# A fused sequence model: the order of turns, projections and values inside the attention's pairs of units

## The chip, the cores and the metric

The kernel runs on one core of one Trainium2 chip. The metric is the device time of one execution in microseconds; a version is timed in several executions and the median is taken. The profile is that of one execution, recorded by the hardware profiler. The engines are TensorE (PE, with its weight loads listed apart as PEld), VectorE (DVE), ScalarE (ACT), GpSimd (POOL) and SyncE (SP).

## The reference

The model is four layers over 16 sequences of 512 tokens with 128 channels, each added to the stream `x`: a state-space layer, a small layer of 8 experts, an attention layer, and a layer of 48 experts whose tokens are chosen by score. The change touches the attention alone. With `xn` the normalised stream:

```
qkv = xn @ w_qkv                      # 16 heads of 64
sim = (q * 64 ** -0.5) @ k.T          # 512 x 512 per head and sequence
attn = softmax(sim)
out = concat_heads(attn @ v) @ w_out
x = x + out
```

After it the rows are normalised again, and their scores for the 48 experts (`logits`) are computed from them in the same loop. All of this is in 32-bit floats.

## The kernel before

`program` runs four stages one after the other: `mamba_and_experts`, `attention`, `choose_tokens`, `chosen_experts`. The order inside `attention` is written out by hand, engine by engine, and the engines meet only by semaphores.

A sequence is cut into 8 pairs of heads (`j`) and each pair into 4 tiles of 128 queries (`t`): 32 units `g = 4 j + t`, each of 128 queries, 512 keys and 2 heads. For a unit:

- TensorE, `score`: both heads against all keys, 64-row operands, into `s_ps` (two buffers).
- VectorE, `maxes`: the negated maximum of each row of both heads.
- ScalarE, `exps`: one exp for each head, which also sums the row, into `probs` (four buffers).
- VectorE, `invert`: the reciprocal of the sums.
- GpSimd, `even`: probabilities times reciprocal, one instruction for each head (line 1035).
- TensorE, `turn`: eight transposes, four for each head, into `pt_ps` (one buffer, one half for each head), with one signal `turned` at the end.
- `turn_half` on ScalarE (head 0) and on VectorE (head 1): the copy out of `pt_ps` into `probs_t` (four buffers).
- TensorE, `weigh`: values times probabilities, 64-column operands, into `o_ps`; `o_copy` on ScalarE takes it out once per pair of heads.

Units are handled two at a time. At an even `g` TensorE does `score(g+2)`, `score(g+3)`, `turn(g)`, `misc(g)`, `weigh(g-2)`, `weigh(g-1)`; at the odd one that follows, `turn` and `misc`. `misc` holds what shares the buffer `m_ps`: the projections of a later pair of heads (keys at `g % 4 == 0`, values at 1, queries at 3), and for the sequence before its output projection (unit 2), the turn of its normalised rows (unit 6) and its logits (unit 10), and for the sequence after the turn of its normalised input (unit 26). A projection waits until the one before it has left `m_ps`; the query projection after a flip waits for that flip's copy on ScalarE (`row_flip`, `norm_flip`).

VectorE takes `maxes` of two units together at an even `g` and `invert` of two units together at the odd `g`; ScalarE does at an even `g` one exp, `turn_half`, and then three exps. `v` holds the values of two pairs of heads. The sequences 1 to 14 are passes of a hardware loop (`Fori`) on every engine; the first and the last are written out. The x rows, the choice of tokens and the weights' loads are not touched.

Of the kernel before, what the change touches and what calls it, by code (L numbers as in the profile page):

```python
# [889 lines left out]
def attention(nc, c, w, loaded, x_all, logits_all, NB):  # L890
# [4 lines left out]
    with ExitStack() as ctx:  # L895
# [28 lines left out]
        k_t = sb("k_t", [P, 2, SEQ])  # L924
        v = sb("v", [P, 2, TPB, P])
        neg_max = sb("neg_max", [P, 2, 2])
# [14 lines left out]
        v_prepared = sem("v_prepared")  # L941
        v_go = sem("v_go")
        g_step = sem("g_step")
        pool_go = sem("pool_go")
        stats_made = sem("stats_made")
# [20 lines left out]
        evened = sem("evened")  # L966
        turned = sem("turned")
        turn_out_act = sem("turn_out_act")
# [21 lines left out]
        AT_ROW_STATS, AT_ROW_NORM = 3, 5  # L990
        AT_NORM = {14: 0, 16: 1, 18: 2, 20: 3, 22: 4}

# [19 lines left out]
        def _(pool):  # L1012
# [17 lines left out]
            def even(i, g):  # L1030

                pool.wait_ge(inverted, i * NU + g + 1)
                pool.sem_inc(pool_go, 1)
                for h in range(2):
                    pool.tensor_scalar(probs[:, g % 4, h, :], probs[:, g % 4, h, :], inv[:, g % 4, h:h + 1], None,  # L1035
                                       ALU.mult).then_inc(evened, 1)
# [23 lines left out]
        def _(act):  # L1060
# [14 lines left out]
            def turn_half(i, g, first):  # L1075
                act.wait_ge(turned, i * NU + g + 1)
                act.wait_ge(summed, i * NU + g - 3) if not first or g >= 4 else None
                act.activation(probs_t[:, g % 4, 0, :, :], pt_ps[:, 0, :, :], ACT.Copy).then_inc(turn_out_act, 1)  # L1078
# [11 lines left out]
            def sequence(i, first, more):  # L1090
                for g in range(NU):
                    if g % 2 == 0 and (more or g + 2 < NU):
                        exps(i, g + 2, 0)
                        turn_half(i, g, first)
                        exps(i, g + 2, 1)
                        exps(i, g + 3, 0)
                        exps(i, g + 3, 1)
                    else:
                        turn_half(i, g, first)
                    if g % 4 == 1:  # L1100
                        if g > 1:
                            o_copy(i, g // 4 - 1)
                        elif not first:
                            o_copy(i - 1, NPAIR - 1)
                    if g == AT_ROW_FLIP and not first:
                        row_flip(i - 1)
                    if g == AT_FLIP and more:
                        norm_flip(i + 1)

            norm_flip(0)  # L1110
# [11 lines left out]
        def _(dve):  # L1122
# [7 lines left out]
            def bn_stats(n, made):  # L1130
                dve.sem_inc(v_go, 1)
                for t in range(TPB):
                    ins = dve.bn_stats(stats[:, t, :], tiles(n)[:, t, :])
                ins.then_inc(made, 1)

            def bn_aggr(n, made, sums_made):
                dve.wait_ge(made, n + 1)
                dve.sem_inc(v_go, 1)
                for t in range(TPB):
                    ins = dve.bn_aggr(moments[:, t, :], stats[:, t, :])  # L1140
                ins.then_inc(sums_made, 1)
# [38 lines left out]
            def v_copy(n, j, first=False):  # L1180
                dve.wait_ge(v_made, n * NPAIR + j + 1)
                dve.wait_ge(summed, n * NU + 4 * j - 4) if not first or j >= 2 else None
                dve.tensor_copy(v[:, j % 2, :, :].rearrange("p k d -> p (k d)"), m_ps[:, :]).then_inc(v_out, 1)

# [9 lines left out]
            def turn_half(i, g, first):  # L1194
                dve.wait_ge(turned, i * NU + g + 1)
                dve.wait_ge(summed, i * NU + g - 3) if not first or g >= 4 else None
                dve.tensor_copy(probs_t[:, g % 4, 1, :, :], pt_ps[:, 1, :, :]).then_inc(turn_out_dve, 1)  # L1197
# [25 lines left out]
            def sequence(i, first, more):  # L1223
                for g in range(NU):
                    ahead = more or g + 2 < NU
                    if g % 2 == 0 and ahead:
                        maxes(i, g + 2)
                        maxes(i, g + 3)
                    if g % 2 == 1 and ahead:
                        invert(i, g + 1)  # L1230
                        invert(i, g + 2)
                    turn_half(i, g, first)

                    if g % 4 == 3:
                        j = g // 4 + 2
                        if j < NPAIR:
                            q_copy(i, j, first)
                        elif more:
                            q_copy(i + 1, j - NPAIR)
# [12 lines left out]
                    if not first:  # L1252
                        residual(i - 1) if g == AT_PROJECT else None
                        row_stat(i - 1) if g == AT_ROW_STATS else None
                        row_norm(i - 1) if g == AT_ROW_NORM else None
                        logit_copy(i - 1) if g == AT_LOGITS else None
                    if more and g in AT_NORM:
# [23 lines left out]
        def _(pe):  # L1281
# [42 lines left out]

            def turn(i, g, first):
                pe.wait_ge(evened, 2 * (i * NU + g) + 2)
                if not first or g:
                    pe.wait_ge(turn_out_act, i * NU + g)
                    pe.wait_ge(turn_out_dve, i * NU + g)
                for h in range(2):  # L1330
                    for kt in range(TPB):
                        ins = pe.transpose(pt_ps[:, h, kt, :], probs[:, g % 4, h, kt * P:(kt + 1) * P], ident[:, :])  # L1332
                ins.then_inc(turned, 1)

            def weigh(i, g, first):
                j, t = g // 4, g % 4
                pe.wait_ge(turn_out_act, i * NU + g + 1)
                pe.wait_ge(turn_out_dve, i * NU + g + 1)
                if t == 0:
                    pe.wait_ge(v_out, i * NPAIR + j + 1)  # L1340
                    pe.wait_ge(o_out, i * NPAIR + j) if not first or j else None
                for kt in range(TPB):
                    for h in range(2):
                        ins = pe.matmul(o_ps[h * DH:(h + 1) * DH, t * P:(t + 1) * P],  # L1344
                                        v[:, j % 2, kt, h * DH:(h + 1) * DH], probs_t[:, g % 4, h, kt, :],
                                        start=kt == 0, stop=kt == TPB - 1, skip_group_check=True)
                ins.then_inc(summed, 1)
# [22 lines left out]
            def misc(i, g, first, more):  # L1370
                if g % 4 == 3:
                    j = g // 4 + 2
# [37 lines left out]
            def sequence(i, first, more):  # L1410

                for g in range(NU):
# [6 lines left out]
                    misc(i, g, first, more)  # L1419
                    for behind in (g - 2, g - 1) if g % 2 == 0 else ():  # L1420
                        if behind >= 0:
# [663 lines left out]
```

## Time and profile before

| | |
|---|---|
| median of 3 runs | 4124.58 us (4118.24 to 4126.75) |
| the profiled execution | 4124.87 us, its span 4123.1 us |
| PE busy | 3268.9 us (79%) |
| PEld busy | 2337.0 us (57%) |
| DVE busy | 2810.7 us (68%) |
| ACT busy | 2198.4 us (53%) |
| POOL busy | 2732.4 us (66%) |
| granted TensorE clock, mean over the span | 0.914 |

Busy time is the sum of an engine's instructions, without those that only wait, signal or issue. In a view in order of time each line is a run of alike instructions: its start, its length, and in brackets how long the engine stood idle before it and what ended that. In a view of waits the numbers are microseconds in all, times, and the longest. The span holds all four stages, and the attention lies between about 1274 and 3320 us.

### The profile page before, as it was taken

To read this page: it belongs to the slowest core of one execution; us is meant where nothing else is said; L and a number is where in the kernel's file an instruction comes from. 1 tells how busy PE (TensorE), PEld (TensorE's weight loads), DVE (VectorE), ACT (ScalarE), POOL (GpSimd) and SP (SyncE) were. 2 spreads that over 40 slices of the span, in tenths; PEclk is the share of its full clock that TensorE was granted. 3 is DMA by queue.
4 is the path that set the end of the run, shared out by engine and by line. 5 is a ranking of instruction groups with operands and counts; after the bars stand their busy time and mean duration, and the time that the engine had idled before them with its cause. 6 is when DMAs were issued, how large, how long until landed. Compare 5 with 4: busy or idle time off the path is not lost. (4 is left out here: it accounts for less than half of the span.)

```text
span 4123.1 us, 70892 instructions
## 1 busy us (share of the span) xinstructions
PE 3268.9 (79%) x24535; PEld 2337.0 (57%) x24535; DVE 2810.7 (68%) x4003; ACT 2198.4 (53%) x4178; POOL 2732.4 (66%) x1790
## 2 busy tenths in 40 slices
PE   3778788787878999999999999999999920155463
PEld 1334334343345877777777777777777720145452
DVE  5888888888874666666676666666667668882121
ACT  6788788787853555555555555555555500042231
POOL 4767767767664888778787778877788710005665
PEclk8999999999998999999999999999999965587786
DMA  3000000010000000000000000000000000005452
GB/s 116 31 24 33 26 32 30 21 36 26 31 11 15 4 5 7 7 7 4 5 7 7 7 4 8 5 7 7 7 4 5 7 6 0 0 1 110 93 93 34
DMA packets 92240, 91.22 MB, mean 22 GB/s; under 512 B 34416, under 2 KB 73072, under 8 KB 91888
## 3 DMA queue, kind: packets, MB, share of 16 engines
q1 hardware_dynamic: 73584, 72.87, 5.9%
q0 software_dynamic: 18432, 14.95, 2.6%
q8 instruction: 190, 3.11, 0.3%
q14 instruction: 34, 0.28, 0.0%
HBM read 71.28 MB, written 16.52 MB: 21 GB/s over the span
## 5 line engine op out<-in xcount | busy, mean ns | idle before, releaser
L1035 POOL TENSOR_SCALAR b_probs<-b_probs,b_inv 128x512 f32<-128x512 f32 x1024 | 1583.6, 1564 | 395.4 <-DVE b_inv L1192 393.7
L1071 ACT ACTIVATE b_probs<-b_s_ps,b_neg_max 128x512 f32<-128x512 f32 x1024 | 694.3, 692 | 672.4 <-DVE b_neg_max L1187 672.4
L339 POOL TENSOR_TENSOR choice_place<-a_h,a_c_row 128x1024 f32<-128x1024 f32 x256 | 545.8, 2137 | 253.5 <-DVE a_h L682 247.1
L1187 DVE TENSOR_REDUCE b_neg_max<-b_s_ps 128x2 f32<-128x1024 f32 x512 | 602.6, 1218 | 105.5 <-PE b_s_ps L1320 105.5
L682 DVE TENSOR_TENSOR_SCAN a_h<-logits_all,a_drive 128x1024 f32<-128x1024 f32 x256 | 585.4, 2287 | 32.8
L778 PE MATMUL a_y_ps<-choice_place,a_ident_f 128*128 128x512 f32 x1024 | 530.6, 643 | 58.1 <-POOL choice_place L339 43.7
L1332 PE MATMUL b_pt_ps<-attention_ident,b_probs 128*128 128x128 f32 x4096 | 559.4, 280 | 7.3 <-POOL b_probs L1035 7.1
L1320 PE MATMUL b_s_ps<-b_k_t,b_q_t 64*128 64x256 f32 x4096 | 513.7, 390 | 20.3 <-issue 18.3
L1332 PEld LDWEIGHTS b_pt_ps<-attention_ident,b_probs 128*128 128x128 f32 x4096 | 438.7, 141 | 138.5 <-issue 113.1
L1344 PEld LDWEIGHTS b_o_ps<-b_probs_t,b_v 128*64 128x64 f32 x8192 | 443.1, 137 | 115.0 <-ACT b_probs_t L1078 84.1
L1344 PE MATMUL b_o_ps<-b_probs_t,b_v 128*64 128x128 f32 x8192 | 505.0, 276 | 0.0
L1320 PEld LDWEIGHTS b_s_ps<-b_k_t,b_q_t 64*128 64x128 f32 x4096 | 376.4, 187 | 168.3 <-issue 116.2
L1197 DVE COPY b_probs_t<-b_pt_ps 128x512 f32<-128x512 f32 x512 | 351.3, 686 | 172.9 <-PE b_pt_ps L1332 167.5
L1078 ACT ACTIVATE b_probs_t<-b_pt_ps 128x512 f32<-128x512 f32 x512 | 303.9, 593 | 290.3 <-PE b_pt_ps L1332 288.4
L1810 POOL DMA_INDIRECT d_xg<-token_rows,d_idx_in x96 | 93.1, 970 | 390.5 <-DVE d_idx_in L1931 361.0
L677 DVE TENSOR_TENSOR a_drive<-a_du,a_b_ps 128x1024 f32<-128x1024 f32 x256 | 313.5, 1225 | 28.5 <-PE a_b_ps L771 6.5
L778 PEld LDWEIGHTS a_y_ps<-choice_place,a_ident_f 128*128 128x128 f32 x1024 | 191.0, 199 | 246.7 <-issue 150.3
L1192 DVE RECIPROCAL b_inv<-b_sums 128x2 f32<-128x2 f32 x512 | 85.0, 168 | 229.7 <-ACT b_probs L1071 229.7
L1824 POOL DMA_INDIRECT out<-d_yw,d_idx_out x96 | 151.3, 1576 | 125.0 <-DMA out<-d_yw,d_idx_out 60.3
L1071 ACT ACTIVATION_READ_ACCUMULATOR b_probs<-b_s_ps,b_neg_max 128x1 f32 x1024 | 214.7, 210 | 0.0
L771 PE MATMUL a_b_ps<-a_proj,a_pick_b 128*128 128x512 bf16 x256 | 102.3, 400 | 137.7 <-DVE a_drive L677 137.6
L480 ACT ACTIVATE logits_all<-a_delta,a_a_neg 128x512 f32<-128x512 bf16 x256 | 183.5, 717 | 27.4 <-DVE a_h L682 21.0
(250 smaller groups left out, 4753.0 us busy)
## 6 DMA issues: line engine op xcount, KB each, us to landing
a_c_row<-a_c_rows SPq DMA_DIRECT2D x64, 512.0 KB, 3.8
d_w<-in_e_w SPq DMA_DIRECT2D x48, 256.0 KB, 3.0
token_rows<-b_xl SPq DMA_DIRECT2D x16, 352.0 KB, 3.5
out<-x_all SPq DMA_DIRECT2D x16, 256.0 KB, 2.3
d_w<-in_e_w SPq DMA_DIRECT2D x48, 64.0 KB, 3.0
d_b<-in_e_b SPq DMA_DIRECT2D x48, 64.0 KB, 3.7
d_xg<-token_rows,d_idx_in POOLq DMA_INDIRECT x96
out<-d_yw,d_idx_out POOLq DMA_INDIRECT x96
```

The source lines that it names most:

```text
L339: pool.tensor_tensor(hc[:, n % 2, :, :], h[:, n % 4, :, :], c_row[:, n, :].unsqueeze(1).to_broadcast([P, 2, SEQ]), ALU.mult).then_inc(hc_m ...
L677: dve.tensor_tensor(drive[:, :, :], du[:, par, :, :], b_ps[:, :].unsqueeze(1).to_broadcast([P, 2, SEQ]), ALU.mult).then_inc(drove, 1)
L682: dve.tensor_tensor_scan(h[:, n % 4, :, :].rearrange("p a b -> p (a b)"), decay[:, n % 4, :, :].rearrange("p a b -> p (a b)"), drive[:, :, ...
L778: ins = pe.matmul(y_ps[:, k, :], ident_f[:, :], hc[:, n % 2, k, :], start=n == 0, stop=n == NST - 1)
L1035: pool.tensor_scalar(probs[:, g % 4, h, :], probs[:, g % 4, h, :], inv[:, g % 4, h:h + 1], None, ALU.mult).then_inc(evened, 1)
L1071: ins = act.activation(probs[:, g % 4, h, :], s_ps[:, g % 2, h, :], ACT.Exp, bias=neg_max[:, g % 2, h:h + 1], accum_out=sums[:, g % 2, h:h ...
L1078: act.activation(probs_t[:, g % 4, 0, :, :], pt_ps[:, 0, :, :], ACT.Copy).then_inc(turn_out_act, 1)
L1187: dve.tensor_reduce(neg_max[:, g % 2, :], s_ps[:, g % 2, :, :], AX.X, ALU.max, negate=True).then_inc(maxed, 1)
L1197: dve.tensor_copy(probs_t[:, g % 4, 1, :, :], pt_ps[:, 1, :, :]).then_inc(turn_out_dve, 1)
L1320: ins = pe.matmul(s_ps[:, g % 2, h, cols], q_t[own_rows, j % 2, t * P:(t + 1) * P], k_t[own_rows, j % 2, cols], start=half == 0, stop=half ...
L1332: ins = pe.transpose(pt_ps[:, h, kt, :], probs[:, g % 4, h, kt * P:(kt + 1) * P], ident[:, :])
L1344: ins = pe.matmul(o_ps[h * DH:(h + 1) * DH, t * P:(t + 1) * P], v[:, j % 2, kt, h * DH:(h + 1) * DH], probs_t[:, g % 4, h, kt, :], start=k ...
```

## The change

TensorE now does both turns of two units before the values: `score` twice, `turn(g)`, `misc(g)`, `turn(g+1)`, `misc(g+1)`, and then `weigh(g-2)` and `weigh(g-1)`. A turn signals after each head (`turned_first`, `turned_second`) and waits for GpSimd's head and for the copy of each half apart. ScalarE and VectorE take one unit at a time: ScalarE `turn_half(g)`, exp, (flip), exp; VectorE `maxes(g+2)`, `turn_half(g)`, copies of projections, `invert(g+2)`. The query projection moves from `g % 4 == 3` to `g % 4 == 2` where the slot is free (units 14, 18, 22 and 30), `o_copy` moves from `g % 4 == 1` to 2 and stands ahead of the unit's other work, the norm steps move on by one unit, `v` is four deep and waits accordingly, and the semaphores `v_go` and `pool_go` become one.

```diff
-        v = sb("v", [P, 2, TPB, P])
+        v = sb("v", [P, 4, TPB, P])
-        AT_NORM = {14: 0, 16: 1, 18: 2, 20: 3, 22: 4}
+        AT_Q = [4 * k + (3 if 4 * k + 2 in (AT_PROJECT, AT_ROW_FLIP, AT_LOGITS, AT_FLIP) else 2) for k in range(NPAIR)]
+        AT_NORM = {15: 0, 17: 1, 19: 2, 21: 3, 23: 4}
...
             def turn_half(i, g, first):
-                act.wait_ge(turned, i * NU + g + 1)
+                act.wait_ge(turned_first, i * NU + g + 1)
...
                 for g in range(NU):
-                    if g % 2 == 0 and (more or g + 2 < NU):
-                        exps(i, g + 2, 0)
-                        turn_half(i, g, first)
-                        exps(i, g + 2, 1)
-                        exps(i, g + 3, 0)
-                        exps(i, g + 3, 1)
-                    else:
-                        turn_half(i, g, first)
-                    if g % 4 == 1:
-                        if g > 1:
+                    if g % 4 == 2:
+                        if g > 2:
                             o_copy(i, g // 4 - 1)
                         elif not first:
                             o_copy(i - 1, NPAIR - 1)
+                    turn_half(i, g, first)
+                    ahead = more or g + 2 < NU
+                    exps(i, g + 2, 0) if ahead else None
                     if g == AT_ROW_FLIP and not first:
                         row_flip(i - 1)
                     if g == AT_FLIP and more:
                         norm_flip(i + 1)
+                    exps(i, g + 2, 1) if ahead else None
...
-                dve.wait_ge(summed, n * NU + 4 * j - 4) if not first or j >= 2 else None
-                dve.tensor_copy(v[:, j % 2, :, :].rearrange("p k d -> p (k d)"), m_ps[:, :]).then_inc(v_out, 1)
+                dve.wait_ge(summed, n * NU + 4 * j - 8) if not first or j >= 3 else None
+                dve.tensor_copy(v[:, j % 4, :, :].rearrange("p k d -> p (k d)"), m_ps[:, :]).then_inc(v_out, 1)
...
                     ahead = more or g + 2 < NU
-                    if g % 2 == 0 and ahead:
-                        maxes(i, g + 2)
-                        maxes(i, g + 3)
-                    if g % 2 == 1 and ahead:
-                        invert(i, g + 1)
-                        invert(i, g + 2)
+                    maxes(i, g + 2) if ahead else None
                     turn_half(i, g, first)
-                    if g % 4 == 3:
+                    if g in AT_Q:
...
                     if not first:
                         residual(i - 1) if g == AT_PROJECT else None
+                        logit_copy(i - 1) if g == AT_LOGITS else None
+                    invert(i, g + 2) if ahead else None
+                    if not first:
                         row_stat(i - 1) if g == AT_ROW_STATS else None
                         row_norm(i - 1) if g == AT_ROW_NORM else None
-                        logit_copy(i - 1) if g == AT_LOGITS else None
...
             def turn(i, g, first):
+                pe.wait_ge(evened, 2 * (i * NU + g) + 1)
+                pe.wait_ge(turn_out_act, i * NU + g) if not first or g else None
+                for kt in range(TPB):
+                    ins = pe.transpose(pt_ps[:, 0, kt, :], probs[:, g % 4, 0, kt * P:(kt + 1) * P], ident[:, :])
+                ins.then_inc(turned_first, 1)
                 pe.wait_ge(evened, 2 * (i * NU + g) + 2)
-                if not first or g:
-                    pe.wait_ge(turn_out_act, i * NU + g)
-                    pe.wait_ge(turn_out_dve, i * NU + g)
-                for h in range(2):
-                    for kt in range(TPB):
-                        ins = pe.transpose(pt_ps[:, h, kt, :], probs[:, g % 4, h, kt * P:(kt + 1) * P], ident[:, :])
-                ins.then_inc(turned, 1)
+                pe.wait_ge(turn_out_dve, i * NU + g) if not first or g else None
+                for kt in range(TPB):
+                    ins = pe.transpose(pt_ps[:, 1, kt, :], probs[:, g % 4, 1, kt * P:(kt + 1) * P], ident[:, :])
+                ins.then_inc(turned_second, 1)
...
-                    for behind in (g - 2, g - 1) if g % 2 == 0 else ():
+                    for behind in (g - 3, g - 2) if g % 2 == 1 else ():
```

## Rows read from the trace of the kernel before

**Rows 1.** Windows, one loop pass: length, busy of each engine, clock, DMA share, GB/s.
```profile
1418.38:1545.36 126.98, 124.36 (x1202) 99.36 (x1201) 85.12 (x154) 66.81 (x171) 102.38 (x70) 1.00 0.02 7
```

**Rows 2.** Waits of TensorE over the whole span: us in all, times, longest.
```profile
PE b_s_ps L1320 <- issue: 18.3, 13, 1.6
...
PE b_m_ps L1295 <- ACT b_xl_t L1088: 13.6, 15, 0.9
...
PE b_pt_ps L1332 <- POOL b_probs L1035: 7.1, 17, 2.0
```

**Rows 3.** The page's groups, values on TensorE: busy us, mean ns of one.
```profile
L1344 PE MATMUL b_o_ps<-b_probs_t,b_v 128*64 128x128 f32 x8192 | 505.0, 276 | 0.0
```

**Rows 4.** Order of time, TensorE, from unit 20's keys on: start, length, instructions.
```profile
1492.48 1.02 PE L1300 MATMUL b_m_ps<-b_xn_t,attention_w_k 128*128 128x512 f32 x2
1493.44 1.97 PE L1344 MATMUL b_o_ps<-b_probs_t,b_v 128*64 128x128 f32 x32
1495.34 1.09 PE L1332 MATMUL b_pt_ps<-attention_ident,b_probs 128*128 128x128 f32 x8
1496.27 1.06 PE L1306 MATMUL b_m_ps<-attention_w_v,b_xn_t 128*128 128x128 f32 x8
1497.25 2.00 PE L1320 MATMUL b_s_ps<-b_k_t,b_q_t 64*128 64x256 f32 x16
1499.18 1.09 PE L1332 MATMUL b_pt_ps<-attention_ident,b_probs 128*128 128x128 f32 x8
1500.20 1.97 PE L1344 MATMUL b_o_ps<-b_probs_t,b_v 128*64 128x128 f32 x32
1502.10 1.09 PE L1332 MATMUL b_pt_ps<-attention_ident,b_probs 128*128 128x128 f32 x8
1503.03 1.02 PE L1295 MATMUL b_m_ps<-b_xn_t,attention_w_q 128*128 128x512 f32 x2
1503.98 0.49 PE L1320 MATMUL b_s_ps<-b_k_t,b_q_t 64*128 64x256 f32 x2
```

**Rows 5.** Order of time, the row flip and the loop's jump back.
```profile
1443.66 0.62 ACT L1088 ACTIVATE b_xl_t<-b_m_ps 128x512 f32<-128x512 f32 x1
...
1444.33 1.13 PE L1295 MATMUL b_m_ps<-b_xn_t,attention_w_q 128*128 128x512 f32 x2 [0.91 <-ACT b_xl_t L1088]
...
1532.41 1.02 PE L1295 MATMUL b_m_ps<-b_xn_t,attention_w_q 128*128 128x512 f32 x2
...
1534.88 2.00 PE L1320 MATMUL b_s_ps<-b_k_t,b_q_t 64*128 64x256 f32 x16 [1.44 <-issue]
```

**Rows 6.** Order of time, the other engines, same units as rows 4.
```profile
1496.47 0.60 ACT L1078 ACTIVATE b_probs_t<-b_pt_ps 128x512 f32<-128x512 f32 x1 [1.13 <-PE b_pt_ps L1332]
1496.47 0.69 DVE L1197 COPY b_probs_t<-b_pt_ps 128x512 f32<-128x512 f32 x1 [0.93 <-PE b_pt_ps L1332]
...
1498.43 2.35 DVE L1187 TENSOR_REDUCE b_neg_max<-b_s_ps 128x2 f32<-128x1024 f32 x2 [0.38 <-PE b_s_ps L1320]
1499.69 0.69 ACT L1071 ACTIVATE b_probs<-b_s_ps,b_neg_max 128x512 f32<-128x512 f32 x1 [2.14 <-DVE b_neg_max L1187]
...
1500.37 0.58 ACT L1078 ACTIVATE b_probs_t<-b_pt_ps 128x512 f32<-128x512 f32 x1
...
1500.85 0.69 ACT L1071 ACTIVATE b_probs<-b_s_ps,b_neg_max 128x512 f32<-128x512 f32 x1
...
1501.51 0.69 ACT L1071 ACTIVATE b_probs<-b_s_ps,b_neg_max 128x512 f32<-128x512 f32 x1
...
1502.33 0.16 DVE L1192 RECIPROCAL b_inv<-b_sums 128x2 f32<-128x2 f32 x1
1502.68 4.64 POOL L1035 TENSOR_SCALAR b_probs<-b_probs,b_inv 128x512 f32<-128x512 f32 x3 [1.38 <-DVE b_inv L1192]
...
1502.99 0.17 DVE L1192 RECIPROCAL b_inv<-b_sums 128x2 f32<-128x2 f32 x1 [0.51 <-ACT b_probs L1071]
1504.09 0.69 DVE L1174 TENSOR_SCALAR b_q_t<-b_m_ps 128x512 f32<-128x512 f32 x1 [0.17 <-PE b_m_ps L1295]
```

More of the change, by code:

```diff
@@ L941, in attention @@
         v_prepared = sem("v_prepared")
-        v_go = sem("v_go")
         g_step = sem("g_step")
-        pool_go = sem("pool_go")
+        go = sem("go")
         stats_made = sem("stats_made")
@@ L966, in attention @@
         evened = sem("evened")
-        turned = sem("turned")
+        turned_first = sem("turned_first")
+        turned_second = sem("turned_second")
         turn_out_act = sem("turn_out_act")
@@ L1032, in even @@
                 pool.wait_ge(inverted, i * NU + g + 1)
-                pool.sem_inc(pool_go, 1)
+                pool.sem_inc(go, 1)
                 for h in range(2):
@@ L1130, in bn_stats @@
             def bn_stats(n, made):
-                dve.sem_inc(v_go, 1)
+                dve.sem_inc(go, 1)
                 for t in range(TPB):
@@ L1137, in bn_aggr @@
                 dve.wait_ge(made, n + 1)
-                dve.sem_inc(v_go, 1)
+                dve.sem_inc(go, 1)
                 for t in range(TPB):
@@ L1194, in turn_half @@
             def turn_half(i, g, first):
-                dve.wait_ge(turned, i * NU + g + 1)
+                dve.wait_ge(turned_second, i * NU + g + 1)
                 dve.wait_ge(summed, i * NU + g - 3) if not first or g >= 4 else None
@@ L1344, in weigh @@
                         ins = pe.matmul(o_ps[h * DH:(h + 1) * DH, t * P:(t + 1) * P],
-                                        v[:, j % 2, kt, h * DH:(h + 1) * DH], probs_t[:, g % 4, h, kt, :],
+                                        v[:, j % 4, kt, h * DH:(h + 1) * DH], probs_t[:, g % 4, h, kt, :],
                                         start=kt == 0, stop=kt == TPB - 1, skip_group_check=True)
@@ L1370, in misc @@
             def misc(i, g, first, more):
-                if g % 4 == 3:
+                if g in AT_Q:
                     j = g // 4 + 2
```

## The prediction

> **What bounds the kernel now.** I read the page first (which engine is full, and where), then the windows of one pass of the attention loop, then the waits of TensorE, then the order of time of one stretch, first TensorE alone and then the others.
>
> The change touches only the attention, which runs from about 1274 to 3320 us of the span, 16 sequences of about 127 us. In one pass TensorE is busy 124.36 of 126.98 us with its clock granted in full [rows 1]. VectorE has 85, ScalarE 67 and GpSimd 102 us. So TensorE sets the pace, and only two things can be gained: its idle 2.6 us per pass, and gaps inside what counts as busy.
>
> The idle part [rows 2], over the whole stage: 18.3 us "issue" before the scores in 13 places (1.4 each), 13.6 us before a query projection in 15 places, waiting for ScalarE's row flip (0.9 each), and 7.1 us before turns, waiting for GpSimd. The 13 are the loop's 13 jumps back: Q starts at 1532.41 and the next scores at 1534.88, 2.47 us later where 0.95 is usual [rows 4, 5], so a jump costs 1.51.
>
> The gaps [rows 4]. Call the blocks S (scores of two units), T (turn of one unit), K, V, Q (projections), W (values of two units). From start to start: S to T 1.93, K to W 0.96, W to T 1.90, T to V 0.93, V to S 0.98, T to Q 0.93, T to W 1.02, Q to S 0.95. T takes 0.93 when V or Q follows and 1.02 when W does: going from full-array work (128*128) to a tiled form costs 0.10. W is 32 matmuls in 1.97 us, the last lasting 0.28 [rows 3, 4]: (1.97 - 0.28)/31 = 0.0545 apart, 32 of them 1.745; leaving W for T costs 0.155. S: (2.00 - 0.49)/14 = 0.108 apart, 16 are 1.72; leaving S costs 0.21. Each pair of units has four such changes of form: S-full-W-full-S.
>
> **The change part by part.**
>
> (1) The new order is S T X T Y W, with X and Y projections or nothing: S-full-W-S. Gone are leaving W for T (0.155) and entering S from full (0.10); new is W straight into S, which the trace of before never shows. Bounds: 0 from the steps inside a block, which lose nothing, to 0.155 + 0.10 = 0.255 if leaving and entering add up. I take 0.155, the row of leaving W, because what is left behind is the same block. K or Q followed by T is taken at 0.86, that is 0.96 less the 0.10 of entering (T followed by V or Q shows no cost between full forms). Saved: 0.10 per pair less rounding, 16 pairs: -1.5 us per pass; the ends are +0.1 (0.255) and -4 (0).
>
> The Trainium skill (TensorEngine Tiling (Array Packing), Key Properties) says that changing the tiling mode drains the array. W and S are different forms, so by that rule W to S costs a drain; the rows agree that each of the three kinds of change costs something. By it the zero end is unlikely; without it the same 0.155 stands.
>
> (2) The extra waits in the middle of a turn. W already has two waits in its middle and S one, and their matmuls lie 0.0545 and 0.108 apart all through, so a wait that is already met costs nothing: 0, at most 0.05 for 32 turns, 1.6 per pass. I take 0.
>
> (3) Two turns now follow each other with only X between, and there is one buffer for turned probabilities. The copies start 1.13 after a full T starts [rows 6]; with ScalarE's head signalled after half a block I estimate 1.13 - 0.46 = 0.67. ScalarE's copy is over at 0.67 + 0.60, the next T starts at 0.93 + 0.86 = 1.79. VectorE's: 1.13 + 0.69 = 1.82, needed at 1.79 + 0.46 = 2.25. Covered. With the short X of four transposes (0.46) the first is needed at 1.39, still covered. With no X (units 2, 6, 10 of the first sequence, where these slots are empty) about 0.45 late each: once, +1.4 us.
>
> (4) The chain for the unit after next, with VectorE and ScalarE now taking one unit at a time. I count from the start of S. max(g+2) starts at 1.18 [rows 4, 6]; ScalarE's copy of T(g) at 1.93 + 0.67 = 2.60; its first exp at +0.48, 3.08 (the max allows 1.18 + 1.26 = 2.44); the reciprocal 1.48 behind that (1501.51, 1502.99), 4.56; GpSimd +0.35, 4.91. It works 1.545 per head: even(g+2) to 8.0. max(g+3) now stands behind that reciprocal: 4.73; exp 5.99; reciprocal 7.47; GpSimd is free at 8.0 and ends even(g+3) at 11.1; +0.05 to TensorE (as from ScalarE's row flip to Q, 1444.28 to 1444.33 [rows 5]), 11.15. Who waits: the second half of T(g+3), and all of TensorE's queue behind it. With the new lengths a K-V cycle is 1.93 + 0.93 + 0.86 + 0.93 + 0.99 + 1.90 = 7.54 and a Q cycle 1.93 + 0.93 + 0.86 + 1.02 + 1.90 = 6.64. That half is due at 1.93 + 0.93 + 0.86 + 0.46 = 4.18 of the next cycle: 11.72 after a K-V cycle (no stall), 10.82 after a Q cycle: 0.34 late. Before, W stood ahead of the second T and gave 1.9 us more of cover. This holds behind the plain Q cycles of units 14, 18 and 22: +1.0. Behind the cycles of units 2 and 10 the long X (output projection, logits) covers it; behind 30 the jump back does; behind 6 and 26 the flip on ScalarE puts the chain 0.48 later but the cycle is longer too: 0.05 each. Sum +1.1, bounds 0 and 3 (rival A).
>
> The same chain makes S(g+3) wait for exp(g+1): free at 7.50, due at 6.64 + 0.86 = 7.50. Nothing to spare, no stall counted.
>
> (5) Row flip. Before, it stood behind four exps; Q waited 0.91 and cost about 1.15 in all. Now it stands behind one exp: starts at 3.74, ends at 4.36, Q due at 1.93 + 0.93 + 0.46 + 0.93 = 4.25, so 0.16 late plus about 0.1 for the restart that the Q rows show (1.06 for 0.95): -0.9 per pass. The norm flip before unit 27's Q cost 0.2 and costs 0.25 now. GpSimd's one late turn per pass (0.35) is gone: W no longer hides it, but it is counted in (4): -0.35.
>
> (6) K to V: k_copy starts 1.06 after K as for Q (1503.03, 1504.09), 2.86 + 1.06 = 3.92, ends 4.61; V is due at 4.65. Covered by 0.04. Were it 0.2 late, +1.6 per pass. The values four deep remove v_copy's wait for W, which is now later; cost 0. The merged semaphores of VectorE and GpSimd: 0. The norm steps one unit later: 0, GpSimd's two small steps fall into its idle time before 4.91, one of them over it by 0.5, in a K-V cycle with 0.6 to spare.
>
> (7) The jump back. The last block is now W (32 short matmuls), not Q (2 long ones). Low end 1.51 as now. If what counts is the time from the start of the last matmul to S, 2.47 - 0.43 = 2.04 now, it is 2.04 less the usual 0.05 + 0.155, 1.8. I take +0.25.
>
> **Sum per pass:** -1.5 + 1.1 - 0.9 + 0.05 - 0.35 + 0.25 = -1.35. 14 passes: -19. The last sequence, without a jump: -1.5, and +1 for W(28, 29), which before filled a wait for GpSimd at the end (my estimate, half of the 1.97 of a W). The first has no flips: -1.5 - 0.35 + 2.2 (six or seven plain Q cycles) + 1.4 = about +2. Together about -17. The profiled execution took 4124.87 us (span 4123.1 and 1.8 around it), the median of the runs shown 4124.58, the same within 0.01%. Forecast 4108 us.
>
> **The rivals.**
>
> A, slower. The chain of (4) is longer than I count: the half signal doesn't start ScalarE earlier than 1.13 after T. Then the chain is 0.46 later in every cycle that follows a Q cycle without cover, five per pass, +2.3, and the short X of units 6 and 26 no longer covers the copy (1.13 + 0.60 + 0.05 against 1.39): +0.8. Net +1.75 per pass, +28 with the ends: 4153 us. It decides from about 0.25 us of extra chain. For it: S(g+3) has nothing to spare. Against: each step has a row and GpSimd still idles 2 us in 14. Chance 0.15.
>
> B. W to S costs the full 0.255: -1.35 + 1.7 = +0.35 per pass, +7: 4132 us. For it: leaving S and entering S both cost. Against: one drain may serve both. Chance 0.13.
>
> C. The jump back costs more. If TensorE's control runs ahead of the array by a number of instructions, short ones give less cover: before, T and Q behind the last W were 20 instructions with their loads and lasted 1.88 us; now the last 20 are ten matmuls of W with their loads, 0.55 us. The jump is met 1.33 us later, 1.05 over my 0.25, 13 times, +14: 4122 us, no change. For it: the rows call the 1.4 us "issue", not a wait. Against: they don't show where the control stands. The Trainium skill (TensorE: Matmul & The Clock Gate, the table at its head) gives TensorE a queue 64 deep; by it the last 64 were Q, T and 44 of W and its loads, 3.1 us, and are now W alone, 1.9 us, which comes to 1.2 and nearly the same; no run here shows the 64. Chance 0.14.
>
> D. W to S is free: -2 per pass more, since a part is lost to the stalls of (4): 4076 us. Chance 0.12.
>
> **How the numbers follow.** Forecast's own case 0.46, nearly all of it below 4116. What a measurement of this kernel can tell from no change is 0.2%, 8 us. Faster: 0.42 + 0.12 = 0.54. Within 0.2%: C, the rest of the forecast's case, half of B: 0.24. Slower: A and the other half of B: 0.22. Range: from half way to D, 4084, to beyond B, 4138; the forecast's own is 4095 to 4118.
>
> **What would show it.** Right: S starts 1.90 after W, T 0.86 after K, TensorE waits for GpSimd some 0.3 us in the middle of the turns of units 17, 21 and 25 (three times a pass), Q of unit 7 waits under 0.3 for the row flip, a pass takes 125.6 us. Wrong: a pass over 127 us, waits of TensorE on exps before scores (A), 2.0 us from W to S (B), a jump of 2.5 or more (C).

## The result, and the profile after

The changed kernel takes 4158.84 us (median of 4 runs, 4152.25 to 4164.11) against 4122.69 (4118.24 to 4126.75): ratio 1.0087, 95% interval 1.0066 to 1.0108. It is 36 us slower, where 4108 (4084 to 4138) was forecast. The profiled execution took 4152.25 us, its span is 4150.5, that is 27.4 more than before; the sums below are made against that.

The waits of TensorE in the changed kernel (us in all, times, longest) answer to [rows 2]:

```profile
PE b_s_ps L1314 <- issue: 36.2, 13, 2.9
...
PE b_pt_ps L1328 <- POOL b_probs L1036: 19.0, 56, 0.9
```

The wait for the row flip (13.6 us, 0.9 each) has gone from the list, and waits for GpSimd in the middle of a turn have come, as forecast. But the idle time at the loop's 13 jumps back has doubled, from 18.3 to 36.2 us. What the reader should look at next is the order of time around one jump, TensorE alone (start, length, instructions):

```profile
1786.36 1.97 PE L1340 MATMUL b_o_ps<-b_probs_t,b_v 128*64 128x128 f32 x32
1791.06 3.64 PE L1314 MATMUL b_s_ps<-b_k_t,b_q_t 64*128 64x256 f32 x16 [2.73 <-issue]
1794.62 0.66 PE L1323 MATMUL b_pt_ps<-attention_ident,b_probs 128*128 128x128 f32 x4
```

From W to S it takes 4.70 us where 1.90 is usual: a gap of 2.80, against 1.51 before [rows 5]. And then the 16 matmuls of S last 3.56 us instead of 1.93. Windows of this block, and of the same block behind another jump (length, busy PE, PEld, DVE, ACT, POOL, clock, DMA share, GB/s), say why:

```profile
1791.06:1794.62 3.56, 3.56 (x16) 2.58 (x17) 1.23 (x1) 0.00 (x0) 1.75 (x2) 0.53 0.02 5
1663.21:1665.14 1.93, 1.93 (x17) 1.50 (x17) 0.76 (x1) 0.00 (x0) 1.76 (x2) 1.00 0.03 8
```

The granted clock is 0.53 in the one and 1.00 in the other: behind the idle stretch TensorE ran at the lower of its levels, 1.2 GHz. That shows as busy time, not as idle. Three passes of the loop, by windows; the second kept its clock behind the jump, the third has no jump:

```profile
1673.72:1803.20 129.48, 125.78 (x1202) 101.05 (x1201) 86.24 (x153) 67.97 (x171) 102.39 (x70) 0.99 0.02 6
1545.86:1673.72 127.86, 124.17 (x1203) 99.98 (x1201) 86.25 (x153) 67.98 (x171) 102.26 (x70) 1.00 0.02 6
3097.11:3222.49 125.38, 124.12 (x1203) 99.83 (x1201) 86.21 (x153) 68.06 (x171) 102.81 (x70) 1.00 0.02 6
```

Eleven of the 13 passes with a jump are like the first. Without its jump (127.86 - 2.79) a pass takes 125.07 us, against 126.98 - 1.51 = 125.47 before [rows 1]: the new order itself is 0.4 us faster in such a pass, but only 0.1 in the pass without a jump (125.38). The account over the stage: 17.9 us more idle at the jumps, about 19 for the clock (11 passes of 1.7), 13 times 0.4 to 0.5 less for the order, is about +30.5 for the 13 passes, as the starts of the output projections show (1680.8 us from the first to the fourteenth, against 1650.4); +2.9 in the first sequence, +2.0 in the last. The stages before and after, in which nothing was changed, came out 8 us shorter in this execution, and that makes 27.4.

The repeating part, a K-V cycle and a Q cycle in full (each from one S to the next, and named for the projections in it), answers to [rows 4]:

```profile
1601.51 2.00 PE L1314 MATMUL b_s_ps<-b_k_t,b_q_t 64*128 64x256 f32 x16
1603.44 0.66 PE L1323 MATMUL b_pt_ps<-attention_ident,b_probs 128*128 128x128 f32 x4
...
1604.37 1.02 PE L1294 MATMUL b_m_ps<-b_xn_t,attention_w_k 128*128 128x512 f32 x2
1605.23 0.60 PE L1323 MATMUL b_pt_ps<-attention_ident,b_probs 128*128 128x128 f32 x4
1606.13 0.66 PE L1328 MATMUL b_pt_ps<-attention_ident,b_probs 128*128 128x128 f32 x4 [0.30 <-POOL b_probs L1036]
1606.62 1.06 PE L1300 MATMUL b_m_ps<-attention_w_v,b_xn_t 128*128 128x128 f32 x8
1607.61 1.97 PE L1340 MATMUL b_o_ps<-b_probs_t,b_v 128*64 128x128 f32 x32
1609.51 2.00 PE L1314 MATMUL b_s_ps<-b_k_t,b_q_t 64*128 64x256 f32 x16
...
1614.19 1.97 PE L1340 MATMUL b_o_ps<-b_probs_t,b_v 128*64 128x128 f32 x32
1616.09 2.00 PE L1314 MATMUL b_s_ps<-b_k_t,b_q_t 64*128 64x256 f32 x16
```

W to S takes 1.90 (1607.61 to 1609.51), K to T 0.86; the Q cycle takes 6.58 (1609.51 to 1616.09; 6.64 forecast) and the K-V cycle behind a Q cycle 8.00 (1601.51 to 1609.51; 7.88 forecast), with TensorE waiting for GpSimd in the middle of the turn of unit 17.

### The profile page after: what moved, and what is told of

It reads as the page before. It is cut to its first block and busy times, and to the rows that moved or that the text cites. A ratio compares the mean times of both kernels' runs of the same rounds, so it can differ in the third digit from the quotient of the medians.

```text
span 4150.5 us, 71850 instructions
## 1 busy us (share of the span) xinstructions
PE 3276.1 (79%) x24535; PEld 2353.2 (57%) x24535; DVE 2824.6 (68%) x4003; ACT 2217.0 (53%) x4178; POOL 2732.9 (66%) x1790
## 5 line engine op out<-in xcount | busy, mean ns | idle before, releaser
L1184 DVE TENSOR_REDUCE b_neg_max<-b_s_ps 128x2 f32<-128x1024 f32 x512 | 625.0, 1221 | 214.1 <-PE b_s_ps L1314 214.1
L1314 PE MATMUL b_s_ps<-b_k_t,b_q_t 64*128 64x256 f32 x4096 | 527.2, 398 | 37.8 <-issue 36.2
L1323 PEld LDWEIGHTS b_pt_ps<-attention_ident,b_probs 128*128 128x128 f32 x2048 | 233.4, 142 | 196.1 <-issue 145.1
L1328 PE MATMUL b_pt_ps<-attention_ident,b_probs 128*128 128x128 f32 x2048 | 314.8, 277 | 19.0 <-POOL b_probs L1036 19.0
L1323 PE MATMUL b_pt_ps<-attention_ident,b_probs 128*128 128x128 f32 x2048 | 325.3, 282 | 2.6 <-ACT b_probs_t L1079 1.7
L1328 PEld LDWEIGHTS b_pt_ps<-attention_ident,b_probs 128*128 128x128 f32 x2048 | 235.7, 142 | 42.5 <-POOL b_probs L1036 38.8
L1072 ACT ACTIVATION_READ_ACCUMULATOR b_probs<-b_s_ps,b_neg_max 128x1 f32 x1024 | 205.5, 201 | 0.0
```

Of the source, the lines that this page charges most:

```text
L1072: ins = act.activation(probs[:, g % 4, h, :], s_ps[:, g % 2, h, :], ACT.Exp, bias=neg_max[:, g % 2, h:h + 1], accum_out=sums[:, g % 2, h:h ...
L1184: dve.tensor_reduce(neg_max[:, g % 2, :], s_ps[:, g % 2, :, :], AX.X, ALU.max, negate=True).then_inc(maxed, 1)
L1314: ins = pe.matmul(s_ps[:, g % 2, h, cols], q_t[own_rows, j % 2, t * P:(t + 1) * P], k_t[own_rows, j % 2, cols], start=half == 0, stop=half ...
L1323: ins = pe.transpose(pt_ps[:, 0, kt, :], probs[:, g % 4, 0, kt * P:(kt + 1) * P], ident[:, :])
L1328: ins = pe.transpose(pt_ps[:, 1, kt, :], probs[:, g % 4, 1, kt * P:(kt + 1) * P], ident[:, :])
```

## The experiments

**Theory J:** the loss sits at the jump, because W is now the block ahead of it; the order itself is no slower. **Rival O:** the order is slower. "Behind" a block means after it on TensorE, and the gap is TensorE's idle time at a jump. Later two more came up: **L**, the layout of the code decides, and **H**, a wait that is met late ahead of the jump decides.

### The loop written out, both orders

```diff
-            with pe.Fori(1, NB - 1) as i:
+            for i in range(1, NB - 1):
                 sequence(i, False, True)
```

The changed kernel: 

> The changed kernel with TensorE's loop over the sequences 1 to 14 written out, so that TensorE never jumps; the other engines keep their loops. Theory J: no gap and no half clock: 13 times 4.5 less, about 4100 us. Rival O: 4140 or more. Should fetching 14 times the code stall TensorE, that would show as idle time spread over the passes.

The kernel before: 

> The kernel before with TensorE's loop written out in the same way. Its jump cost 1.51 us, 13 times: about 4103 us. Against the changed kernel written out, this gives the worth of the new order without any jump: theory J expects them within 6 us, the new order ahead by 0.4 us per pass (125.1 against 125.5 in the passes without a jump).

Measured: the changed one 4108.80 us (ratio to the kernel before 0.9967, 0.9955 to 0.9979), the one before 4096.53 (0.9941, 0.9927 to 0.9954). One pass of the changed order, then one of the old, by windows:

```profile
1547.66:1673.06 125.40, 124.13 (x1203) 99.79 (x1201) 86.32 (x153) 68.06 (x171) 102.42 (x70) 1.00 0.02 6
```

```profile
1538.64:1664.12 125.48, 124.30 (x1203) 99.33 (x1202) 85.19 (x154) 66.88 (x171) 102.37 (x70) 1.00 0.02 6
```

Every pass of either is like this to 0.02 us, with no "issue" ahead of S, and the code written out 14 times costs nothing that shows. Taking TensorE's jumps out gives 50 us in the changed kernel and 26 in the one before. In the 13 passes themselves it is 50.6 (1680.8 to 1630.2) and 19.1 us (1650.4 to 1631.2), and there the 30.4 us by which the changed kernel was slower are gone: the jumps are where the loss sits. Most of what the 26 has beyond 19.1 lies in the stages outside the attention. In the profiled executions of all the kernels here without added instructions these stages take between 2062 and 2073 us, though nothing was changed in them, so that some 10 us of a difference between two kernels can come from there. In a pass the orders differ by 0.08 us, not by the 0.4 of the looped passes, as the gap behind the jump had given GpSimd time and hidden one of the turns' waits. All in all the two written-out kernels are 12 us apart. Of the 13.3 us between their two profiled executions, 2.5 lie in the first sequence and 1.5 in the last, -1.1 in the passes, and 10.4 in the stages before and after the attention, in which the two don't differ; the cause of those is open. Rival O falls as a cause of 36 us, but the new order is not ahead either.

### W last in the old order

```diff
-                    for behind in (g - 2, g - 1) if g % 2 == 0 else ():
+                    behinds = (g - 2, g - 1) if g % 2 == 0 else ()
+                    if more and g == NU - 2:
+                        behinds = ()
+                    if more and g == NU - 1:
+                        behinds = (NU - 4, NU - 3)
+                    for behind in behinds:
```

> The kernel before, with one thing changed: in the last pair of units of a pass the values of units 28 and 29 come after the turn of 31 and the query projection, so that W is the last block ahead of the jump. Theory J: idle 2.8 instead of 1.4 us and scores at half clock in most passes, 3.0 us more per jump, and about 0.5 us for the two turns that now adjoin: 13 times 3.5, about 4168 us. Rival O: only the 0.5 us and the 1.3 that the trace of the changed kernel shows as idle at most, 4129 to 4146 us.

Measured: 4203.79 us (1.019, 1.0173 to 1.0207), 36 more than the 4168 expected; the profiled execution took 4186.40. TensorE at one jump, and its waits ahead of S over the span:

```profile
1790.89 1.06 PE L1332 MATMUL b_pt_ps<-attention_ident,b_probs 128*128 128x128 f32 x8 [1.26 <-DVE b_probs_t L1197]
1791.79 1.02 PE L1295 MATMUL b_m_ps<-b_xn_t,attention_w_q 128*128 128x512 f32 x2
1792.75 1.97 PE L1344 MATMUL b_o_ps<-b_probs_t,b_v 128*64 128x128 f32 x32
1798.38 2.73 PE L1320 MATMUL b_s_ps<-b_k_t,b_q_t 64*128 64x256 f32 x16 [3.66 <-issue]
1801.04 1.97 PE L1332 MATMUL b_pt_ps<-attention_ident,b_probs 128*128 128x128 f32 x8
...
PE b_s_ps L1320 <- issue: 45.4, 13, 3.9
```

One block moved in one of 16 pairs, and the mean idle time per jump is 3.5 us (45.4 in 13) instead of 1.4. Here the second turn waits too (1.26 us, no block between it and the first), and S and T behind the jump run partly at the lower clock. The sign and the place are J's; the size is larger, and the next experiment shows what it goes with.

### The jump behind the turn of unit 31

```diff
+                if not first:
+                    weigh(i - 1, NU - 4, False)
+                    weigh(i - 1, NU - 3, False)
                 for g in range(NU):
...
-                    for behind in (g - 3, g - 2) if g % 2 == 1 else ():
+                    for behind in (g - 3, g - 2) if g % 2 == 1 and (g < NU - 1 or not more) else ():
```

> The changed kernel, but the values of units 28 and 29 are done at the head of the next pass instead of as its last block, so that the jump back stands behind the turn of unit 31. Theory J (the whole loss sits at the jump: 2.8 us idle plus scores at half clock, because W is many short instructions): the last instructions now are turns, Q and scores. If the control's lead is about 10 matmuls with loads (3.35 us in all, less 0.93 + 0.86 of cover), the gap is about 1.5 us, the clock stays up, some 3 us less per pass, 13 passes: about 4119 us. If the lead is about 32 matmuls with loads (4.6 us in all, cover 4.3), the gap is 0.3: about 4104 us. Rival O (the order of turns and values is itself slower, the jump only part of it): at most 1.3 us per pass come back, 4142 us or more.

Measured: 4217.82 us (1.0231, 1.0217 to 1.0245). Both of J's sizes fell. Rival O's 4142 or more is met, but it too had the kernel no slower than the changed one, and this is 59 us slower:

```profile
1528.22 0.60 PE L1328 MATMUL b_pt_ps<-attention_ident,b_probs 128*128 128x128 f32 x4
1533.66 1.53 PE L1340 MATMUL b_o_ps<-b_probs_t,b_v 128*64 128x128 f32 x11 [4.84 <-issue]
1536.70 2.61 PE L1340 MATMUL b_o_ps<-b_probs_t,b_v 128*64 128x128 f32 x21 [1.51 <-issue]
```

There are now two stops per jump: 4.84 us ahead of W, and 1.51 in the middle of W, behind 11 matmuls. The program has no wait there (those of W stand ahead of the 16 matmuls of each unit), which points to instructions that hadn't arrived. So I read the transfers that bring them in the trace (the queue "instruction", 16 KB each). Their times are those of the trace. How well its DMA stamps line up with the engines' isn't measured here, but the stores of the rows for the experts fit: in them the first packet starts 0.9 us after the issue, and the last one ends 0.6 ahead of the semaphore.

| kernel | ahead of the jump | gap, mean | transfers just ahead | the last one starts, against the end of the block | work starts after its end |
|---|---|---|---|---|---|
| before | Q | 1.41 | 1 | 1.3 us ahead | 1.6 |
| changed | W | 2.78 | 2, about 1.6 apart | 0.1 ahead | 1.5 |
| before, W last | W | 3.49 | 2 in 11 of 13, 0.1 to 1.2 apart | 0.1 ahead | 1.6 |
| values after the jump | T | 4.76 | 2, 0.2 to 0.7 apart | 0.5 behind | 2.3 |

A single transfer takes 0.9 to 1.5 us, and one that overlaps another up to 2.5. That is the size that J lacked: with W last in the old order two overlap in most passes, and the two jumps of the 13 with a single one have gaps of 2.77 and 2.34 us, as in the changed kernel. In the kernel of this section a third transfer starts 0.2 to 0.8 us behind the start of W, and W goes on 1.2 to 1.6 us after its end. The page counts 190 transfers before and 14 more in the changed kernel, but only 173 and 175 in the two written out, so a loop spares no transfers. Of the changed kernel's page:

```profile
q8 instruction: 204, 3.34, 0.3%
```

### Moving the code without touching the work

Theory L came from that. Each of these four kernels has instructions added on TensorE ahead of the attention:

```diff
+            for _ in range(64):
+                pe.sem_inc(go, 1)
             norm_turn(0, first=True)
```

> The changed kernel with 64 instructions more on TensorE ahead of the attention's first matmul (increments of a semaphore that nobody waits for); order, waits and work are untouched. Theory L (layout: TensorE's program arrives in pieces of 16 KB; in the changed kernel one more piece is fetched just ahead of the one that the jump needs, because the loop's end lies just behind the place where the next piece in line is asked for): the shift moves that place away from the jump, the gap falls from 2.8 to 1.5-2.0 us, the scores behind it run at full clock: 4122 to 4135 us. Theory J (what counts is that W, short instructions, is the last block): no difference, 4150 to 4162.

> As the one with 64, with 128 instructions more. Theory L: the place lies half a piece ahead of the jump, so its fetch is long over; gap 1.5-2.0, 4122 to 4135 us. Theory J: 4150 to 4162.

> As before with 192 instructions more. Theory L: 4122 to 4135 us, or, should the place fall behind the jump, one fetch less per pass. Theory J: 4150 to 4162.

> The kernel before with 32 such instructions more on TensorE. In its trace the piece in line that follows the loop's last one would be asked for about where the jump already is (fetches lie some 13 us apart, the last one 15 us ahead of the scores behind the jump). Theory L: 32 instructions more put its place just ahead of the jump, two fetches in a row, gap 2.8 and half clock in most passes: about 4160 us with not one matmul moved. Theory J: 4123 as before.

Measured: 4153.87, 4168.48 and 4230.70 us for 64, 128 and 192 in the changed kernel (1.0079, 1.0115 and 1.027), and 4127.08 for 32 in the one before (1.0014, 1.0005 to 1.0024). The additions themselves cost some 0.16 us each: the trace has 11.0, 20.9 and 30.7 us idle ahead of the attention's first matmul, where 8.7 is the wait that was there. The rest comes from the jump, as far as it isn't in the stages outside. With 64 and 128 there is again a single transfer ahead of it, and the gap hardly changes (one jump with 64):

```profile
1797.26 1.97 PE L1340 MATMUL b_o_ps<-b_probs_t,b_v 128*64 128x128 f32 x32
1801.82 3.49 PE L1314 MATMUL b_s_ps<-b_k_t,b_q_t 64*128 64x256 f32 x16 [2.59 <-issue]
```

With 192 two transfers overlap ahead of S, the mean gap is 3.67, and each pass stops a second time. With 32 in the old kernel the second transfer appears as foreseen, but costs 0.3 us a jump, not 1.3. The waits of 192, then those of 32:

```profile
PE b_s_ps L1314 <- issue: 63.4, 26, 3.9
...
PE b_s_ps L1320 <- issue: 21.8, 13, 1.9
```

So L is true as a mechanism (a shift of the code alone moves the time by 57 us between 64 and 192 instructions, taking off what they cost) and false as the cause here: in the changed order the gap behind W is 2.52 and 2.63 in the mean with one transfer and 2.78 with two that don't overlap. Only overlapping ones, as with 192, make it 3.5 or more.

### The jump at other places

The order of work stays; only the point at which TensorE's loop begins is moved. Behind the values of units 28 and 29 in the old order:

```diff
-            with pe.Fori(1, NB - 1) as i:
-                sequence(i, False, True)
+            with pe.Fori(1, NB - 1) as i:
+                units(i - 1, False, True, NU - 1)
+                units(i, False, True, 0, NU - 1)
...
```

`units` does the units from a first one up to a last one, each by its `head` (scores, turn, `misc`) and its `values`; what the loop leaves out stands ahead of it and behind it.

> The kernel before, same order of work, TensorE's loop begun one unit later: the jump back now stands behind the values of units 28 and 29, ahead of the turn of 31. Theory H (held): the jump is met by TensorE's control some 1.9 us plus 22 ns per instruction after the last wait that is met late, and the work behind it starts 1.95 us after that; the gap is what the array's queued work doesn't cover. Here W is the last block as in the changed kernel, but no wait near it is met late (the copies of unit 29's turn are over 3 us before W): gap 1.0 to 2.2, 4117 to 4132 us. Theory J (W as the last block is what costs): gap 2.8 and scores or turns at half clock, 4155 to 4165.

And behind the output projection:

```diff
-            with pe.Fori(1, NB - 1) as i:
-                sequence(i, False, True)
...
+            def upto(i):
+                units(i, False, True, 0, AT_PROJECT)
+                head(i, AT_PROJECT, False, True)
+            def rest(i):
+                values(i, AT_PROJECT, False)
+                units(i, False, True, AT_PROJECT + 1)
...
+            upto(1)
+            with pe.Fori(1, NB - 2) as i:
+                rest(i)
+                upto(i + 1)
+            rest(NB - 2)
...
```

> The changed kernel, same order of work, with the jump moved behind the output projection (64 records of 0.112 us, 7.15 us, and no wait inside): TensorE's loop runs from there to there. Theory H: the control is through with the projection's instructions long before the array, the fetch is hidden, gap 0 to 0.4, no half clock: 4107 to 4114 us (4108.8 with the loop written out). If a jump always costs 1.5 us or more: 4127 or more.

> The kernel before with the jump moved to the same place. Theory H: 4096 to 4103 us (4096.5 with the loop written out). If a jump always costs 1.5 us: 4116 or more.

Measured: behind W 4200.28 us (1.0192, 1.0175 to 1.0209); behind the projection 4128.91 in the changed order (1.0021, 1.0012 to 1.0031) and 4134.40 in the old one (1.0029, 1.0017 to 1.0041; one of its seven executions took 8443.64 us, and nothing on record says why). First the one behind W, then the changed order with the jump behind the projection:

```profile
1796.57 1.97 PE L1344 MATMUL b_o_ps<-b_probs_t,b_v 128*64 128x128 f32 x32
1801.42 0.63 PE L1332 MATMUL b_pt_ps<-attention_ident,b_probs 128*128 128x128 f32 x4 [2.89 <-issue]
1804.10 1.01 PE L1332 MATMUL b_pt_ps<-attention_ident,b_probs 128*128 128x128 f32 x4 [2.04 <-issue]
```

```profile
1803.12 7.31 PE L1349 MATMUL b_m_ps<-attention_w_o,b_o_t 128*128 128x128 f32 x64
1811.98 0.63 PE L1323 MATMUL b_pt_ps<-attention_ident,b_probs 128*128 128x128 f32 x4 [1.55 <-issue]
```

Theory H falls at both places, and no run here bears out its 1.9 us and 22 ns an instruction. Behind W, with no wait met late near it, the gap at this jump is 2.95 (1796.57 to 1801.42 is 4.85, less 1.90), with one transfer. And 7 us of projection without a wait inside hide nothing: the gap is 1.7 in the mean of 12 jumps in the changed order and 1.9 in the old one, and the clock fell at 2 and 3 of the 12. What held is the plain alternative that stood beside H, a jump always costs 1.5 us or more (4127 or more, 4116 or more). Where the transfer starts is telling: 1.1 to 1.4 us ahead of the end of Q, 1.05 ahead of the end of P (the output projection), and about 0.1 ahead of the end of W, in the old order and in the new. The next piece is never asked for long ahead of the array; with the last block that moment moves by 1.2 us.

### The query projection last again, in the changed order

```diff
-                    misc(i, g, first, more)
+                    misc(i, g, first, more) if g < NU - 1 else None
                     for behind in (g - 3, g - 2) if g % 2 == 1 else ():
...
+                    misc(i, g, first, more) if g == NU - 1 else None
```

> The changed kernel with one block moved in the last pair of units of a pass: the query projection comes behind the values instead of between the turns of 30 and 31, so that Q, two long matmuls, is again the last block ahead of the jump. Theory J (the gap follows from the last block: 1.5 behind Q, 1.8 behind P, 2.8 behind W; above some 2.5 us of it the clock falls to its lower level): gap 1.5, no scores at half clock; 1.3 idle and 1.7 of slow scores less, about 0.5 more for the two turns that now adjoin and 0.3 that the wait behind the jump no longer covers; 2.2 us less in 13 passes, about 4128 us. If something else in the changed kernel makes the jump dear: 4150 or more.

Measured: 4142.84 us (1.0051, 1.0033 to 1.0069), 16 us less than the changed kernel, where 31 were expected. The gap is 1.76 in the mean, with two transfers ahead of S, as in the changed kernel. One jump:

```profile
2566.42 3.15 PE L1314 MATMUL b_s_ps<-b_k_t,b_q_t 64*128 64x256 f32 x16 [1.91 <-issue]
```

Even behind 1.91 us the clock fell here, in 3 of 13 passes (129.5 us instead of 127.6), against 11 of 13 in the changed kernel and none of 13 before. The gap expected was 1.5; with 32 added instructions in the old kernel, which also has two transfers and Q last, it is 1.68. That is half of the confirmation: the last block sets most of the gap, and the clock loss is a matter of how often, not of a limit at 2.5 us as I had written.

### The flips alone, on the old order

The old kernel has one weakness that the change mended: the row flip behind four exps. Moved alone (the same four lines go from their place at the end of the unit):

```diff
                         exps(i, g + 2, 1)
+                        if g == AT_ROW_FLIP and not first:
+                            row_flip(i - 1)
+                        if g == AT_FLIP and more:
+                            norm_flip(i + 1)
                         exps(i, g + 3, 0)
```

> As b_jump_P, and on ScalarE the row flip and the norm flip stand behind the second exp of their pair of units instead of behind the fourth. The query projection of unit 7 waited 0.91 us for the flip and cost 1.15: that should go, 1.0 us less in 15 sequences, 4083 to 4090 us, if the two exps that are now 0.5 us later make nothing late.

> The kernel before with TensorE's loop written out, and the row flip and the norm flip on ScalarE behind the second exp of their pair of units. The two single effects measured so far: 26 us for the loop, and 1.4 us in each of 15 sequences for the flips (125.47 to 124.08 us in the passes without a jump). If they add: about 4076 us, ahead of both kernels.

Measured: 4107.38 us with the jump behind the projection (0.9971, 0.9958 to 0.9983), 27 less than without the flips, though not the 4083 to 4090 expected, since the jump there costs 1.9; and 4081.13 us with the loop written out (0.9905, 0.9884 to 0.9926; 4076 expected), faster than both kernels by 42 and 78 us. A pass of the latter:

```profile
1541.98:1666.07 124.09, 123.81 (x1203) 99.28 (x1202) 84.94 (x154) 66.89 (x171) 102.54 (x70) 1.00 0.02 6
```

Against 125.48 that is 1.39 us less, and TensorE is idle for 0.3 us of a pass. The early flips alone are worth more on the old order than the whole change (0.08), which has them too: by the difference, an estimate, the rest of the change costs 1.3 us per pass.

## Why the prediction was wrong

The sign was wrong, and the jump alone turned it: it costs 2.8 us per pass, where all else was to save 1.6. But the forecast gain would not have come without it either. The order saves 0.08 us per pass (125.48 to 125.40 with both loops written out), and the first and the last sequence are 4.9 us longer where 1.5 had been counted.

- **Step 7, the jump back, failed.** I wrote +0.25 us per pass. It is +1.4 of idle time (1.41 to 2.78), and 1.7 of slow scores behind it in 11 of 13 passes, together 2.8 on average, 37 us in the stage. The idle time was mis-sized, and the clock was put at nothing without a reason. Rival C had the idle part right (+1.3, 4122 us), but by luck, for a reason that didn't hold: it counted instructions that give cover, and the experiments show that 7 us of projection give no more cover than two matmuls of Q. Neither it nor the forecast asked what 2.8 us of idle time do to the clock. In the trace of before the clock never fell at a jump, and I took that as given.
- **Step 1 was right.** W to S takes 1.90, K to T 0.86, the Q cycle 6.58 for 6.64. By the Trainium skill (TensorEngine Tiling (Array Packing), Key Properties) a change of tiling mode drains the array; the trace agrees, 0.155 us between W and S. Rivals B and D fall with it. A plain Q cycle is 0.15 shorter than before (6.73 to 6.58).
- **Step 2 was right.** The matmuls of a turn lie as close as before across the wait in its middle: S to K takes 2.86 us (1601.51 to 1604.37), which is the 1.93 and 0.93 of the two blocks.
- **Step 4 was right in its mechanism and too small.** The stalls come behind the plain Q cycles, in the second half of the turns of units 17, 21 and 25; each costs 0.46 instead of 0.34 (8.00 for 7.54). With the loop written out there is a fourth in each pass, which the gap at the jump had hidden. Rival A falls: ScalarE's copy starts on the first head's signal (0.69 us after the turn, 0.67 estimated), and no S waits for an exp inside the loop.
- **Step 5 was right.** The cycle with the row flip takes 7.38 us, where its terms (1.93 + 0.93 + 0.46 + 0.93 + 0.96 + 1.90, and 0.26 late) make 7.37; the long wait is gone.
- **Step 6 missed.** k_copy is late by 0.1, not early by 0.04, in five cycles (7.65 for 7.54), and that eats what step 1 saves there, as such a cycle took 7.63 before; and unit 3's query projection, behind the residual, waits 0.2. With the larger stalls of step 4 that is the 1.2 us per pass by which the order gave 0.4 and not 1.6.
- **Step 3 was right** inside the loop, where no turn waits for a copy, and near for the first sequence, where turns adjoin: it came out 2.9 us longer, 2 had been counted.
- **The last sequence** was to gain 0.5 us and lost 2.0: TensorE waits for GpSimd 3.6 us in it, against 2.0 before.

What stays open is why the next piece of instructions is asked for later behind W. W has 64 instructions (32 matmuls and their loads) in 1.9 us, the densest block, and the control may simply be no faster than the array there; no run separates that from the block's form. That the work waits for the transfer is read from the stamps, and no run changed the transfer alone. Nor was a kernel tried that keeps its clock behind every gap of 2.8 us: the clock's share (19 us) is read from the two jumps of 13 that kept it.

## What to carry to other kernels

A hardware loop's jump back is an edge of the schedule: look which block stands ahead of it and which behind, and price it with the clock that may fall in the gap, not only with its idle time. When a reordering of a saturated engine saves tenths of a microsecond per step, write the loop out in both versions first; that separates the order from the edge, and here it was worth more than the reordering. And split a change that bundles several moves: one part of it, the early flips, was worth 1.39 us per pass alone, and the whole 0.08.

## What the runs showed of the hardware

- TensorE stood idle at a loop's jump back for 1.4 to 1.8 us in the mean behind Q, 1.7 to 2.0 behind a projection of 7 us, 2.5 to 2.8 behind W (3.5 to 3.7 where two transfers of instructions overlapped), and 4.8 behind a turn. Written out, the same work had no such stop, and 13 passes took 1631.2 instead of 1650.4 us.
- The work behind a jump started 1.5 to 2.5 us after the end of the last 16 KB transfer of instructions ahead of it (by the trace's stamps), and in three kernels a second stop of 1.0 to 2.6 us followed a few matmuls on, which ended 1.2 to 1.6 us after the next transfer did. Shifting the code by 192 instructions made the changed kernel 50 us slower net of what they cost.
- Behind some idle stretches TensorE's clock fell to its lower level (0.5 granted) and behind others of the same length not: at 11 of 13 jumps where the stretch is 2.8 us in the mean, 3 of 13 where it is 1.76, none where it is 1.4. Over all the runs here it fell at none of the jumps with less than 1.9 us.
